# Decoder layer: softmax denominators by matmuls with ones, division after PV, rows sent pair by pair

**Profiler page.** How to read it: one execution, slowest core, us unless ns; L and a number is a source line. 1 busy time by engine, 2 the same in 40 slices (tenths; PEclk the granted TensorE clock), 3 DMA queues, 4 the chain that set the end, 5 groups by cost and what they waited for, 6 DMA issues and landing times.

```text
span 321.0 us, 6381 instructions
## 1 busy us (share of the span) xinstructions
PE 270.3 (84%) x1759; PEld 195.9 (61%) x1760; DVE 219.0 (68%) x668; ACT 158.4 (49%) x502; POOL 171.9 (54%) x212
## 2 busy tenths in 40 slices
PE   4799998879999895979698599999999999990830
PEld 4654486725565563656246388888888888860620
DVE  1587498969989899896189236666666666660680
ACT  2412188688887864863240145555555555520040
POOL 8500004686556437777778116666665655662780
PEclk9999999999999999999799789999999999995785
DMA  8999990000000000299995515544444444302951
GB/s 228 331 348 285 195 173 7 0 0 3 0 4 2 2 0 16 63 358 329 279 329 206 146 41 144 153 134 130 134 130 116 139 137 116 82 0 95 354 166 43
DMA packets 41767, 43.48 MB, mean 135 GB/s; under 512 B 5475, under 2 KB 39567, under 8 KB 41744
## 3 DMA queue, kind: packets, MB, share of 16 engines
q1 hardware_dynamic: 37184, 34.75, 40.2%
q0 software_dynamic: 4560, 8.44, 7.9%
HBM read 29.47 MB, written 17.76 MB: 147 GB/s over the span
## 4 chain that ended last, share of the span: by engine, by line
PE 55%; DVE 18%; POOL 10%; issue 6%; DMA 5%; ACT 2%; SPq 1%; POOLq 0%; DVEq 0%
PE bank L707 18%; PE bank L721 9%; POOL sorted_rows L1322 8%; PE bank L604 6%; PE bank L694 4%; PE bank L497 4%; PE bank L615 2%; PE bank L545 2%; PE bank L714 2%; PE bank L634 2%; DVE negmax L953 2%; DMA region_q<-in_ctx_dram 2%; DVE ssum L956 2%; DVE big L860 2%; DVE res L1084 1%
## 5 line engine op out<-in xcount | busy, mean ns | idle before, releaser
L1355 POOL DMA_INDIRECT routed_rows<-region_w,dest x63 | 62.0, 984 | 51.9 <-issue 33.5
L707 PE MATMUL bank<-big,region_q 128*128 x252 | 66.5, 388 | 0.4 <-ACT region_q L1224 0.4
L707 PEld LDWEIGHTS bank<-big,region_q 128*128 128x128 f32 x252 | 48.7, 194 | 7.4 <-issue 0.8
L1224 ACT ACTIVATE region_q<-bank,nw 128x128 f32<-128x128 f32 x126 | 39.3, 364 | 14.3 <-PE bank L694 14.1
L1046 DVE TENSOR_TENSOR region_q<-bank,region_q 128x128 f32<-128x128 f32 x63 | 18.4, 291 | 38.3 <-ACT region_q L1228 38.3
L1228 ACT ACTIVATE region_q<-bank 128x128 f32<-128x128 f32 x63 | 17.5, 277 | 50.3 <-PE bank L707 50.3
L721 PE MATMUL bank<-big,region_q 128*128 x126 | 37.8, 382 | 0.0
L1322 POOL DMA_INDIRECT sorted_rows<-region_v,row_i x32 | 32.8, 1026 | 8.7 <-issue 8.7
L604 PE MATMUL bank<-big,region_q 128*128 128x512 f32 x64 | 35.4, 640 | 2.5 <-ACT region_w L1198 1.3
L1335 POOL TENSOR_TENSOR region_w<-region_w,sinv 128x512 f32<-128x512 f32 x20 | 20.9, 1043 | 19.9 <-DVE sinv L967 19.8
L1056 DVE TENSOR_SCALAR region_w<-bank,region_q 128x256 f32<-128x256 f32 x63 | 30.1, 477 | 0.0
(11 more groups left out here) (207 smaller groups left out, 540.9 us busy)
## 6 DMA issues: line engine op xcount, KB each, us to landing
big<-in_L_ffn_w_dram SPq DMA_DIRECT2D x6, 1408.0 KB, 19.4
region_q<-sorted_rows SPq DMA_DIRECT2D x63, 129.0 KB, 2.1
sorted_rows<-fill SPq DMA_DIRECT2D x1, 4128.0 KB, 32.6
big<-routed_rows SPq DMA_DIRECT2D x8, 512.0 KB, 7.3
big<-in_L_ffn_w_dram SPq DMA_DIRECT2D x3, 1280.0 KB, 12.5
res<-in_x_dram SPq DMA_DIRECT2D x2, 512.0 KB, 4.7
out_dram<-res SPq DMA_DIRECT2D x8, 128.0 KB, 2.1
routed_rows<-region_w,dest POOLq DMA_INDIRECT x63, 2.3
```

Source lines behind the costliest of these rows:

```text
L707: ins = mm(bank[2 + i % 2][:, 0:GU], xe_T[i % 2][:, c, :], big[:, c * GU:][:, bass.ds(at, GU)], start=(c == 0), stop=(c == KC - 1))
L1224: ins = a.activation(xe_T[i % 2][:, c, :], bank[i % 2][:, c * P:(c + 1) * P], ACT.Copy, scale=nw[:, c:c + 1])
L1355: g.indirect_dma_start(routed_rows[:, :], bass.IndirectOffsetOnAxis(ap=dest[:, i:i + 1], axis=0), y_e[i], None, bounds_check=last_row, oob ...
```

**Starting point.**

| | before |
|---|---|
| time, median of 3 runs | 325.4 us (323.46 to 325.41) |
| span of the profiled execution | 321.0 us |
| TensorE matmul busy | 270.3 us (84%) |
| VectorE busy | 219.0 us (68%) |
| ScalarE busy | 158.4 us (49%) |
| GpSimd busy | 171.9 us (54%) |
| score matmuls start | 65.8 to 133.6 us |
| last PV matmuls start | 143.57 us |
| sends of rows to the sorted table | 32, of which 5 lie before 138 us |

**Reference program.**

```python
q = (x @ Wq).reshape(b, n, N_HEADS, HEAD_DIM)      # 32 heads of 8
k, v = jnp.split(ctx @ Wkv, 2, axis=-1)            # each (b, ctx_n, 32, 8)
q = apply_axial_rope(q, pos_map)
k = apply_axial_rope(k, ctx_pos_map)
logits = jnp.einsum('bqhd,bkhd->bhqk', q, k) * scale
w = jax.nn.softmax(logits, axis=-1)
attn = jnp.einsum('bhqk,bkhd->bqhd', w, v)
return attn.reshape(b, n, 256) @ Wout + bout
...
scores = jax.nn.softmax(flat.astype(jnp.float32) @ router_w.T, axis=-1)
topk_w, topk_ids = lax.top_k(scores, K)            # K = 4
ids = topk_ids.reshape(-1)
sort_idx = jnp.argsort(ids)
xs = jnp.take(flat, sort_idx // K, axis=0)
gu = lax.ragged_dot(xs, w1, group_sizes)
```

**Change tried.** The probabilities stay unnormalised. For each unit, as many matmuls as PV has, with a matrix of zeros and ones (`same_head`) in place of the values, put each head's denominator in the columns 256 to 511 of the output bank, laid out as the output is. Once every four units VectorE takes the reciprocal of these columns (128 x 256) and multiplies the output with it; ScalarE's copy of the output goes. The sums on VectorE, the accumulating reads on ScalarE and the multiplications on GpSimd go. VectorE shifts a unit one step after its maximum, seven of the eight blocks in place of six. The transposes come 3 steps after the scores and PV 4 steps (5 and 6 before), with 4 buffers of probabilities (6 before). The third pair's routing steps move into the loop. GpSimd sends each pair's eight blocks when the pair is placed, and makes the gains of pair i + 2 behind the sends of pair i.

```diff
-    ACT_PAIRS = 2
+    ACT_PAIRS = 1
-        SUM_LAG, T_LAG, PV_LAG = 2, 5, 6
-        AT = dict(y=(16, 24, 32), add=(16, 24, 32), gains=(15, 23, 31), norm=(19, 27), turned=(20, 28),
-                  h_out=(20, 28), copies=(22, 30), scored=(22, 30), route=(22, 30), weigh=(23, 31),
-                  ranked=(26, 34), place=(25, 33))
+        SHIFT_LAG, T_LAG, PV_LAG = 1, 3, 4
+        STEPS = UNITS + PV_LAG
+        out_at = lambda tile: PV_LAG + 4 * tile + 3
+
+        def after_pair(lag):
+            return tuple(out_at(2 * i + 1) + lag for i in range(PR))
+        AT = dict(y=after_pair(2), add=after_pair(2), norm=after_pair(4), turned=after_pair(5), h_out=after_pair(5),
+                  copies=after_pair(5), scored=after_pair(6), route=after_pair(6), weigh=after_pair(7),
+                  ranked=after_pair(8), place=after_pair(8))
...
# TensorE
                     for k in range(BLK):
                         for l in range(2):
-                            ins = mm(ps(("O", tile))[32 * k:32 * k + 32, at:at + S], vbd_m[:, u * BLK + k, l, :],
+                            mm(ps(("O", tile))[32 * k:32 * k + 32, at:at + S], vbd_m[:, u * BLK + k, l, :],
+                               probs_T[u % 2][:, k * P + l * S:k * P + (l + 1) * S], start=(l == 0), stop=(l == 1),
+                               tile_position=(0, 32 * k))
+                        for l in range(2):
+                            ins = mm(ps(("O", tile))[32 * k:32 * k + 32, KC * P + at:KC * P + at + S], same_head[:, l, :],
                                      probs_T[u % 2][:, k * P + l * S:k * P + (l + 1) * S], start=(l == 0), stop=(l == 1),
                                      tile_position=(0, 32 * k))
...
             pe.wait_ge(ld_sh, 48)
-            turned(PR - 2)
             projected(PR - 1)
-            scored(PR - 2)
             shared_up(0)
-            ranked(PR - 2)
             shared_up(1, ("g",))
             turned(PR - 1)
...
# VectorE
+            def divided(tile):
+                wait_full(dve, ("O", tile))
+                v.reciprocal(den_inv[:, :], ps(("O", tile))[:, KC * P:2 * KC * P]).then_inc(den_ready, 1)
+                dve.wait_ge(den_ready, tile + 1)
+                ins = v.tensor_tensor(oT[:, :, tile * P:(tile + 1) * P],
+                                      ps(("O", tile))[:, 0:KC * P].rearrange("p (c t) -> p c t", c=KC),
+                                      den_inv[:, :].rearrange("p (c t) -> p c t", c=KC), ALU.mult)
+                drained(ins, ("O", tile), "V")
...
-                    v.tensor_reduce(ssum[:, u % PROBS, ACT_PAIRS:], grid(probs[u % PROBS])[:, ACT_PAIRS:, :], AX, ALU.add)\
-                        .then_inc(sums_done, 1)
...
-                    v.reciprocal(sinv[:, u % PROBS, :], ssum[:, u % PROBS, :]).then_inc(rinv_ready, 1)
...
+                if s > PV_LAG and (s - PV_LAG) % 4 == 0:
+                    divided((s - PV_LAG) // 4 - 1)
...
-            norm_h(PR - 2)
+            divided(TT - 1)
             add_y(PR - 1)
-            route(PR - 2)
-            place_rows(PR - 2)
             norm_h(PR - 1)
             route(PR - 1)
             place_rows(PR - 1)
...
# GpSimd
-            for u in range(UNITS):
-                if u < POOL_UNITS:
-                    pool.wait_ge(rinv_ready, u + 1)
-                    grid = probs[u % PROBS].rearrange("p (r k) -> p r k", r=PAIRS)
-                    g.tensor_tensor(grid, grid, sinv[:, u % PROBS, :].unsqueeze(2).to_broadcast([P, PAIRS, S]), ALU.mult)\
-                        .then_inc(probs_ready, 1)
-                for i in due("gains", u):
-                    gains(i)
-                    number_rows(i)
-                if u >= SEND_FROM:
-                    sort_rows(sent // TOP, (sent % TOP,))
-                    sent += 1
...
+            gains(0), number_rows(0)
+            gains(1), number_rows(1)
+            for i in range(PR):
+                sort_rows(2 * i), sort_rows(2 * i + 1)
+                if i + 2 < PR:
+                    gains(i + 2), number_rows(i + 2)
```

More of the change, by code:

```diff
@@ L55, in decoder_layer @@
     ACT_SPREAD = KC
-    ACT_PAIRS = 2
+    ACT_PAIRS = 1
     UNITS = B * KC
     BLK = HG // 4
-    POOL_UNITS = UNITS - 2
     NT = (T * TOP + E * (P - 1)) // P
@@ L161, in decoder_layer @@
         keep = sb("keep", [P, 512])
-        probs = [region_w[:, 512 * i:512 * i + 512] for i in range(4)] + [keep[:, :], r1(KC * PAIRS * T, 512)]
+        probs = [region_w[:, 512 * i:512 * i + 512] for i in range(4)]
         PROBS = len(probs)
+        same_head = sb("same_head", [P, 2, 4 * HD])
+        den_inv = sb("den_inv", [P, KC * P])
         fill = sb("fill", [P, ROW])
@@ L183, in decoder_layer @@
         negmax = sb("negmax", [P, 4, PAIRS])
-        ssum = sb("ssum", [P, PROBS, PAIRS])
-        sinv = sb("sinv", [P, PROBS, PAIRS])
         logit = sb("logit", [P, TT, E])
@@ L227, in decoder_layer @@
         x1_ready, bias_added = sem("x1_ready"), sem("bias_added")
-        vbd_zero = sem("vbd_zero")
+        vbd_zero, denominators = sem("vbd_zero"), sem("denominators")
         kbd_by_dve, kbd_by_act = sem("kbd_by_dve"), sem("kbd_by_act")
-        shifted, rinv_ready = sem("shifted"), sem("rinv_ready")
-        probs_ready, last_probs_ready = sem("probs_ready"), sem("last_probs_ready")
+        shifted, probs_ready = sem("shifted"), sem("probs_ready")
+        den_ready = sem("den_ready")
         pv_done = sem("pv_done")
-        scores_max, sums_done = sem("scores_max"), sem("sums_done")
+        scores_max = sem("scores_max")
         h_ready, x2_ready, copies_ready, dest_ready = sem("h_ready"), sem("x2_ready"), sem("copies_ready"), sem("dest_ready")
@@ L279, in decoder_layer @@
             group(("qT", i), "A")
-        SUM_LAG, T_LAG, PV_LAG = 2, 5, 6
-        AT = dict(y=(16, 24, 32), add=(16, 24, 32), gains=(15, 23, 31), norm=(19, 27), turned=(20, 28),
-                  h_out=(20, 28), copies=(22, 30), scored=(22, 30), route=(22, 30), weigh=(23, 31),
-                  ranked=(26, 34), place=(25, 33))
+        SHIFT_LAG, T_LAG, PV_LAG = 1, 3, 4
[6 more added lines that the diff above has]
+                  ranked=after_pair(8), place=after_pair(8))
         def due(name, s):
             return [i for i, at in enumerate(AT[name]) if at == s]
-        BESIDE = PR - 2
-        SEND_FROM = 24
         idle_sum = lambda s: 6 + ((s - PV_LAG) // 4 + 1) % 2
-        for s in range(UNITS + PV_LAG):
+        for s in range(STEPS):
             if s < UNITS:
@@ L307, in decoder_layer @@
                 group(("O", (s - PV_LAG) // 4), None, 6 + (s - PV_LAG) // 4 % 2)
-            if s < UNITS:
-                DRAINS["A"].append(("S", s))
+            if 0 <= s - SHIFT_LAG < UNITS:
+                DRAINS["A"].append(("S", s - SHIFT_LAG))
             DRAINS["A"] += [("hT", i) for i in due("h_out", s)]
-            if s >= PV_LAG and (s - PV_LAG) % 4 == 3:
-                DRAINS["A"].append(("O", (s - PV_LAG) // 4))
-        for s in range(UNITS + PV_LAG):
+        for s in range(STEPS):
+            if s > PV_LAG and (s - PV_LAG) % 4 == 0:
+                DRAINS["V"].append(("O", (s - PV_LAG) // 4 - 1))
             for name, reading in (("rank", "place"), ("r", "route"), ("y", "add")):
                 DRAINS["V"] += [(name, i) for i in due(reading, s)]
+        DRAINS["V"].append(("O", TT - 1))
+        assert AT["place"][PR - 2] == STEPS - 1 and AT["y"][PR - 1] >= STEPS
         def shared_group(n, names=("g", "u")):
@@ L318, in shared_group @@
                 group((name, n), None, ((2, 3), (6, 7), (0, 4), (2, 3))[n][name == "u"])
-        group(("hT", PR - 2), "A", 6)
         group(("y", PR - 1), None, 5)
-        group(("r", PR - 2), None, 3)
         shared_group(0)
-        group(("rank", PR - 2), None, 0)
         shared_group(1, ("g",))
@@ L336, in decoder_layer @@
         DRAINS["A"] += [("g", n) for n in range(2 * KC)]
-        DRAINS["V"] += [("y", PR - 1), ("r", PR - 2), ("rank", PR - 2), ("r", PR - 1), ("rank", PR - 1), ("u", 0), ("u", 1),
+        DRAINS["V"] += [("y", PR - 1), ("r", PR - 1), ("rank", PR - 1), ("u", 0), ("u", 1),
                         ("total", 0), ("u", 2), ("u", 3), ("tables", 0)]
@@ L597, in _ @@
             pe.wait_ge(kbd_by_dve, 1)
-            for s in range(UNITS + PV_LAG):
+            pe.wait_ge(denominators, 1)
+            for s in range(STEPS):
                 if s < UNITS:
@@ L609, in _ @@
                     acquire(pe, ("T", u))
-                    if u < POOL_UNITS:
-                        pe.wait_ge(probs_ready, u + 1)
-                    else:
-                        pe.wait_ge(last_probs_ready, u - POOL_UNITS + 1)
+                    pe.wait_ge(probs_ready, u + 1)
                     for k in range(4):
@@ L796, in copy_out @@
                 drained(v.tensor_copy(dst, src), key, "V")
+            link(v.memset(same_head[:, :, :], 0.0))
+            for half in range(2):
+                for l in range(2):
+                    h = 2 * half + l
```

(50 more changed lines are left out.)

**After the run.** Slower: a run takes 10.1% more time than it did.

The changed kernel takes 356.2 us (median of 4 runs, 355.63 to 358.76), the kernel before 324.7 us (median of 4). The ratio is 1.101, with a 95% interval of 1.0955 to 1.1059: the change makes the kernel slower by a tenth.

The account below looks back on a forecast made before the run. TensorE's longer units were to end the loop near 153 us, and GpSimd's chain of sends to set the stage's end at 181 us, 3 to 4 us later; 325.4 + 3.6 = 329.0 us, range 323 to 334.

Parts of the forecast that it names:

- as many matmuls with ones as PV has, so about 0.38 us more a unit, 2.25 us against 1.87 us: TensorE in the attention loop: the added matmuls cost as much as PV's, giving 72 us over 32 units.
- some 5 us: Attention loop: TensorE stalls about this long on the three score banks when VectorE routes.
- TensorE, and no longer VectorE, would be the loop's limit: Attention loop: VectorE gets shorter and TensorE longer, 2.25 us a unit against 1.87 us.
- The end of the loop: Attention loop: ends near 153 us, 9 us later than before the change.
- the end of the sends: GpSimd's chain of sends behind the loop: ends at 181 us, 3 to 4 us later than before.
- the rest of the sum: Loop and after: 72 us of units, about 11 us other pieces, some 5 us stalls, then sends; 329.0 us in all.
- The tail: Behind the loop: 16 sends wait for the last pair's statistics, some 6 us after the loop, at 159 us.
- the fourth pair's eight wait for their rows: GpSimd's last eight sends: rows ready near 171 us behind the shared matmuls, then 10 us of sends.
- The moved load of the weights: Late expert weights, behind the loop: load moves back 3 to 4 us and may collide with the first gathered rows.

**Why the prediction was wrong.**

The forecast was 329.0 us with a range of 323 to 334 us; the measured time is 356.2 us. The direction, slower, held, the size did not. **The main cause of the outcome is that each unit's matmuls with ones, issued strip by strip between those of PV, cost TensorE 0.95 us in place of the 0.38 us forecast.** The second cause is that of eight reciprocals of 128 x 256 on VectorE, 1.75 us each, four stood in TensorE's way with their full length, and that TensorE's clock fell behind two of these waits; the forecast had no term for them. Putting the ones in a loop of their own took 17.0 us off, a copy in place of the reciprocal 10.8 us, and both together 28.3 us, which left 327.9 us against 325.0 us for the kernel before, run beside it.

- The step "as many matmuls with ones as PV has, so about 0.38 us more a unit, 2.25 us against 1.87 us" was mis-sized: the unit took 2.82 us. It took the cost of PV's sixteen passes (a pass is one of the two records that a matmul leaves in the trace) as a price per pass. That price held only since the four strips of 32 output partitions ran interleaved, with passes 13 to 14 ns apart where one strip gives one every 56 ns. The new order put eight passes of one strip in a row, and only two strips overlapped. The excess is 0.57 us a unit, 18 us in 32 units. With the ones in a loop of their own behind PV and nothing else changed, the 32 passes took 0.62 us, and the ones added 0.24 us, less than the 0.38 us forecast. A unit was 0.70 us shorter, 22 us in all, of which 17.0 us came through, as TensorE then waited 5.1 us more.
- The division had no term in the sum; its one allowance for waits, "some 5 us", was for VectorE's routing. It took 1.75 us for the reciprocal and 0.43 us for the multiply, eight times. In the loop the kernel before had reciprocals of 128 x 8 and smaller, up to 0.19 us each, in which the price per column does not show. Replacing the reciprocal with a copy of 0.42 us gave back 10.8 us. Eight times the difference is 10.7 us, but that they agree is chance: the traces show 6.2 us less waiting of TensorE, almost all of it at four of the eight divisions, and a clock that no longer fell, some 3.6 us by an estimate (0.94 over 60 us, and 1.00 with the copy). The Trainium skill, in "VectorE: DVE Perf Modes", section "First, the fixed hardware budget", tells that a reciprocal runs as an iterative divide with a repeat count of 8; the trace agrees that it is dearer than a copy of its shape, with 1747 ns against 415 ns.
- That TensorE, and no longer VectorE, would be the loop's limit was right: VectorE waited 33.0 us for the scores between 66 and 150 us.
- The end of the loop, forecast at 153 us, came at 181.5 us. With the ones in a loop of their own and a copy for the reciprocal it came at 151.4 us, the last send began at 180.5 us (181 us was forecast as the end of the sends), and the time was 327.9 us. So the rest of the sum was about right, part of it by luck, as terms offset each other: the ones cost less than thought once they were in order (2.11 us a unit against 2.25 us, 4.5 us in all), the waits more (TensorE stood idle for 8.4 us in the loop, against some 5 us).
- The tail was read rightly in kind: sixteen sends behind the loop, held by the last pair's statistics, 8.3 us after the loop in place of 6. They ran unbroken, where the forecast had the fourth pair's eight wait for their rows; the last send began 28.3 us after the loop, and the forecast had 28 us from the loop to the end of the sends. The moved load of the weights did not collide with the gathered rows: from the last send's start to the end of the span it is 143.4 us, and was 144.0 us.
- The work that left VectorE, ScalarE and GpSimd bought nothing. Without the matmuls with ones and with a copy for the reciprocal, the kernel took 324.7 us against 325.5 us for the kernel before. In that run the last send began at 177.1 us, as before (177.0 us). Two things were seen in its trace and not tested by a change: TensorE waits 1.8 to 2.1 us ahead of the turn of each of three pairs, for the multiplication that empties its bank, and 1.0 us more where VectorE routes, and GpSimd stands all but idle from its sixteenth send, begun at 147.0 us, to the seventeenth at 157.0 us, since the fourth pair's gains stand ahead of the third pair's sends.

**What to carry to other kernels.**

When matmuls smaller than the array share it by strips, the cost of one more is not the mean of those that are there: it hangs on how many of one strip stand in a row. Here four strips overlapped with two matmuls of a strip in a row, and two strips with four in a row; so keep the row short, and give each group of matmuls its own loop over the strips. Orders with still shorter rows were not run. Before moving a division behind a reduction, price it by its new shape: one reciprocal over 256 columns here cost as much as nine over 8 columns, and where the loop's limiting engine waits on its result it is paid in full, at times with a lower clock behind it. Where that engine has other work in its order, it is hidden for the most part: four of the eight cost TensorE 0.28 us or nothing.

**What the runs showed of the hardware.**

- Matmuls on strips of 32 output partitions run at a quarter of the spacing (13 to 14 ns against 56 ns) when four strips are interleaved. With eight passes of a strip in a row two strips overlap, and the later strip's passes start ahead of the earlier strip's last ones. What limits the overlap to two, a depth of a queue or something else, no run here tells.
- A float32 reciprocal of 128 x 256 from PSUM takes 1747 ns on VectorE, a copy of the same shape and source 415 ns, a multiply 425 ns; of 128 x 8 it takes about 190 ns.
- After 3.1 us without a matmul (109.8 to 112.9 us) the granted clock was 0.72 over 114 to 120 us. With the copy in the reciprocal's place, where the wait was 1.8 us, the same stretch had 1.00. Such a wait alone does not bring the lower clock: the kernel before stood for 3.1 us (124.1 to 127.2 us) and had 1.00 over 120 to 126 and over 126 to 132 us. In the kernel without ones, eight microseconds at 0.50 followed a stretch in which TensorE was busy for 1.32 us of 4, and the mean granted clock of the loop was 0.90, where the changed kernel had 0.96; so less work for TensorE cost part of its own gain.
